# The token list of a mixture-of-experts layer: 64 indirect scatters issued from a loop with staging buffers, or written out and read in place

## What was changed

The loop over tiles, the copies to `addr_st` and `entry_st`, these buffers and the waits on the landings go. All 64 scatters are written out and read `addr` and `entry` themselves. The two semaphores that counted landings become one, on which SyncE waits for all 64 before it loads the list.

```diff
-        addr_st = [sb(f"addr_st{q}", [P, K], I32) for q in range(2)]
-        entry_st = [sb(f"entry_st{q}", [P, K, 2], I32) for q in range(2)]
...
-            for q in range(2):
-                sp.wait_ge((listed0, listed1)[q], 16 * K * (NT // 2))
+            sp.wait_ge(listed, 16 * K * NT)
             sp.dma_start(list_sb[:], list_dram.rearrange("(p b) w -> p b w", p=P)).then_inc(list_loaded, 16)
...
             pool.wait_ge(finals_step, F_ADDR)
-            def list_copy(t, q, wait):
-                if wait:
-                    pool.wait_ge((listed0, listed1)[q], 16 * K * (t // 2) if type(t) is int else 8 * K * (t - q))
-                pool.tensor_copy(addr_st[q][:], addr[:, bass.ds(t, 1), :]...).then_inc(entries_copied, 1)
-                pool.tensor_copy(entry_st[q][:]..., entry[:, bass.ds(t, 1)]...).then_inc(entries_copied, 1)
-            def list_scatter(t, q):
+            for t in range(NT):
                 for r in range(K):
-                    pool.indirect_dma_start(out=list_dram, out_offset=bass.IndirectOffsetOnAxis(ap=addr_st[q][:, r:r + 1], axis=0),
-                                            in_=entry_st[q][:, r, :], in_offset=None).then_inc((listed0, listed1)[q], 16)
-            list_copy(0, 0, False)
-            pool.wait_ge(entries_copied, 2)
-            list_copy(1, 1, False)
-            list_scatter(0, 0)
-            with pool.Fori(1, NT // 2) as k:
-                for q in range(2):
-                    t = 2 * k - 1 + q
-                    pool.wait_ge(entries_copied, 2 * t + 2)
-                    list_copy(t + 1, q, True)
-                    list_scatter(t, 1 - q)
-            pool.wait_ge(entries_copied, 2 * NT)
-            list_scatter(NT - 1, 1)
+                    pool.indirect_dma_start(out=list_dram, out_offset=bass.IndirectOffsetOnAxis(ap=addr[:, t, r:r + 1], axis=0),
+                                            in_=entry[:, t, r, :], in_offset=None).then_inc(listed, 16)
```

More of the change, by code:

```diff
@@ L329, in perceiver_block @@
         prefix_done = sem("prefix_done")
-        entries_copied = sem("entries_copied")
-        listed0 = sem("listed0")
-        listed1 = sem("listed1")
+        listed = sem("listed")
         list_loaded = sem("list_loaded")
@@ L558, in _ @@
             pool.wait_ge(finals_step, F_ADDR)
-            def list_copy(t, q, wait):
-                if wait:
-                    pool.wait_ge((listed0, listed1)[q], 16 * K * (t // 2) if type(t) is int else 8 * K * (t - q))
-                pool.tensor_copy(addr_st[q][:], addr[:, bass.ds(t, 1), :].rearrange("p o k -> p (o k)")).then_inc(entries_copied, 1)
-                pool.tensor_copy(entry_st[q][:].rearrange("p k w -> p (k w)").bitcast(F32), entry[:, bass.ds(t, 1)].rearrange("p o k w -> p (o k w)").bitcast(F32)).then_inc(entries_copied, 1)
-            def list_scatter(t, q):
-                for r in range(K):
-                    pool.indirect_dma_start(out=list_dram, out_offset=bass.IndirectOffsetOnAxis(ap=addr_st[q][:, r:r + 1], axis=0),
-                                            in_=entry_st[q][:, r, :], in_offset=None).then_inc((listed0, listed1)[q], 16)
-            list_copy(0, 0, False)
-            pool.wait_ge(entries_copied, 2)
-            list_copy(1, 1, False)
-            list_scatter(0, 0)
-            with pool.Fori(1, NT // 2) as k:
-                for q in range(2):
-                    t = 2 * k - 1 + q
-                    pool.wait_ge(entries_copied, 2 * t + 2)
-                    list_copy(t + 1, q, True)
-                    list_scatter(t, 1 - q)
-            pool.wait_ge(entries_copied, 2 * NT)
-            list_scatter(NT - 1, 1)
+            for t in range(NT):
+                for r in range(K):
+                    pool.indirect_dma_start(out=list_dram, out_offset=bass.IndirectOffsetOnAxis(ap=addr[:, t, r:r + 1], axis=0),
+                                            in_=entry[:, t, r, :], in_offset=None).then_inc(listed, 16)
             def sc_sem(q):
```

## The computation

```python
def _route(x2d, router_weight, e_bias):          # 2048 tokens, E = 16 experts, K = 4 of them for each token
    scores = jax.nn.sigmoid(x2d @ router_weight.T)
    ...                                          # two of four groups, then the top 4 experts
    tw = jnp.take_along_axis(scores, tidx, axis=1)
    return (tidx, tw / (jnp.sum(tw, -1, keepdims=True) + 1e-20) * 2.5)

def _moe_forward(h, ...):                        # h: 2048 x 512, each expert 512 -> 256 -> 512
    tidx, tw = _route(h, router_weight, e_bias)
    ...                                          # routed: sum over the 4 experts of tw * expert(h)
    shared = _mlp(h, sh_gate_w, sh_up_w, sh_down_w)
    return routed + shared

x = x + _L0_xattn_ref(_layernorm(x), ctx, ctx, mask)      # cross attention, 32 batches of 64 queries, 512 keys
x = x + _L0_attn_ref(_layernorm(x), Wq, bq, Wk, bk, Wv, bv)  # causal self attention
x = x + _L0_ffn_ref(_layernorm(x), ...)                   # the mixture of experts
```

## Where the time went without the edit

| what | value |
|---|---|
| median of three runs | 963.53 us |
| profiled execution: its time, its span | 960.78 us, 959.1 us |
| TensorE busy in the span | 878.1 us (92%) |
| GpSimd busy in the span | 341.5 us (36%) |
| TensorE busy and granted clock, 455 to 485 us | 30.00 of 30.00 us, 1.00 |
| the same, 515 to 545 us | 28.22 of 30.00 us, 1.00 |
| the same, 545 to 560 us | 6.13 of 15.00 us, 0.58 |
| twelve gate and up matmuls of a routed block, at 556.04 us and at 574.62 us | 5.12 us, 2.75 us |
| scatters of the list (L570) | 64, first at 427.4 us, last at 541.8 us, median 0.958 us, longest 2.042 us |
| load of one expert (1536 KB) | 6.7 us from issue to landing |

### Profiler output for the unedited kernel

The page is one execution under the profiler, slowest core; times in us unless marked ns, Lnnn a source line. Parts: engine busy times, 40 slices in busy tenths (PEclk is TensorE's granted clock), DMA queues, the critical chain, the costliest instruction groups (busy, mean ns, idle before and its releaser), DMA issues.

```text
span 959.1 us, 17280 instructions
## 1 busy us (share of the span) xinstructions
PE 878.1 (92%) x4244; PEld 644.0 (67%) x4245; DVE 491.6 (51%) x1258; ACT 351.6 (37%) x746; POOL 341.5 (36%) x477
## 2 busy tenths in 40 slices
PE   4899999999999987878999679999999999999984
PEld 1456666666656555657888568788787877877763
DVE  2656666766666666684334333363347333543350
ACT  2433333333333325211223233463357334543441
POOL 1000000000000000016565625767566755665542
PEclk9999999999999998799999989999999999999998
DMA  9966666666556650511112355687669856785633
GB/s 347 369 230 251 256 247 258 253 247 226 219 219 230 229 220 22 187 45 45 60 50 66 104 213 97 123 235 175 109 145 266 224 108 109 202 195 108 106 58 45
DMA packets 42198, 165.44 MB, mean 172 GB/s; under 512 B 7872, under 2 KB 8128, under 8 KB 35392
## 3 DMA queue, kind: packets, MB, share of 16 engines
q1 hardware_dynamic: 23104, 125.26, 35.8%
q0 software_dynamic: 19072, 39.93, 22.1%
HBM read 131.98 MB, written 33.18 MB: 172 GB/s over the span
## 4 chain that ended last, share of the span: by engine, by line
PE 67%; DMA 12%; issue 7%; POOL 6%; DVE 4%; ACT 2%; DVEq 1%; ACTq 0%; POOLq 0%; SPq 0%
PE psQ L1437 10%; PE psR L1437 9%; PE psO L1437 8%; PE psS L1336 6%; PE psO L1343 6%; PE psA L1317 5%; PE psQ L1329 5%; POOL list_dram L570 5%; PE psO L1329 5%; PE psR L1329 5%; DMA list_dram<-entry_st,addr_st 4%; DMA out_dram<-acc,idxs 3%; PE psB L1317 2%; DMA ctxT_sb<-in_ctxT_dram 2%; PE psO L1411 2%
## 5 line engine op out<-in xcount | busy, mean ns | idle before, releaser
L1437 PE MATMUL psQ<-wts,xh 128*128 (+1 forms) x432 | 141.9, 410 | 15.6 <-issue 8.1
L519 POOL TENSOR_TENSOR rstd<-veps,minus_half 128x1 f32<-128x1 f32 x48 | 26.3, 549 | 352.8 <-DVE veps L895 352.8
L1437 PE MATMUL psR<-wts,xh 128*128 (+1 forms) x432 | 140.3, 406 | 3.4 <-DVE wts L1281 1.9
L1437 PE MATMUL psO<-wts,h_hi_T 128*128 (+1 forms) x432 | 133.7, 391 | 4.1 <-DVE h_lo_T L1009 4.1
L598 POOL DMA_INDIRECT out_dram<-acc,idxs x76 | 122.0, 1605 | 38.7 <-POOL idxg L591 21.4
L1009 DVE TENSOR_TENSOR h_lo_T<-psB,h_hi_T 128x256 fp32r<-128x256 f32 x108 | 45.7, 423 | 129.6 <-ACT h_hi_T L768 129.6
L1437 PEld LDWEIGHTS psQ<-wts,xh 128*128 128x128 f32 x432 | 79.3, 193 | 34.6 <-issue 19.5
L1437 PEld LDWEIGHTS psO<-wts,h_hi_T 128*128 128x128 f32 x432 | 81.2, 188 | 21.7 <-DVE h_lo_T L1009 3.2
L1437 PEld LDWEIGHTS psR<-wts,xh 128*128 128x128 f32 x432 | 78.3, 191 | 19.2 <-issue 5.4
L1437 PE MATMUL psQ<-wts,xl 128*128 (+1 forms) x216 | 86.0, 398 | 0.0
L1437 PE MATMUL psR<-wts,xl 128*128 (+1 forms) x216 | 85.5, 396 | 0.0
(11 more groups left out here) (196 smaller groups left out, 1472.5 us busy)
## 6 DMA issues: line engine op xcount, KB each, us to landing
ctxT_sb<-in_ctxT_dram SPq DMA_DIRECT2D x16, 2048.0 KB, 7.9
ctx_sb<-in_ctx_dram SPq DMA_DIRECT2D x16, 2048.0 KB, 7.7
raw<-in_ew_dram SPq DMA_DIRECT2D x16, 1536.0 KB, 6.7
acc<-in_x_dram SPq DMA_DIRECT2D x16, 256.0 KB, 8.0
mask_sb<-in_mask_dram SPq DMA_DIRECT2D x32, 128.0 KB, 3.0
xn_dram<-xn SPq DMA_DIRECT2D x16, 256.0 KB, 4.3
xT_dram<-xT SPq DMA_DIRECT2D x16, 256.0 KB, 3.0
xraw<-xT_dram SPq DMA_DIRECT2D x16, 256.0 KB, 2.7
```

Of the source, the lines that this page charges most:

```text
L1437: ins = pe.matmul(ps[:], a[:, c], w(c), start=first and k == 0, stop=last and k == 3 * chunks - 1)
```

## Timing with the edit

New time over old: 0.9928, so faster.

The kernel with the change takes 955.12 us (median of 20 runs, 951.62 to 961.07), the kernel before 963.21 us on the same chip (20 runs, 957.68 to 967.21). The ratio is 0.9928 with a 95% interval from 0.9908 to 0.9949: about 8 us, faster by 0.7%. The profiled execution took 955.04 us, with a span of 953.4 us.

A forecast was written before the change was run, and what follows sets the result against it. GpSimd's list barely bounds the routed experts' start, TensorE's chain the rest. Idle time and clock give 11 to 12 us, the store's hold costs 2 to 3, leaving 9: 963.5 - 9 = 954.5 us, between 949 and 961.

The forecast's parts named there:

- GpSimd's list sets the start of the routed experts, but only just: Before the routed experts: TensorE works on shared experts until 544.1 us, then waits 8.18 us for the first gathered rows.
- 64 steps of 1.26 us end the scatters near 508 us, some 28 us or more earlier: GpSimd's list: without landing waits and copies, 64 back-to-back steps take 81 us, ending near 508 us instead of 543.
- A queue without landing waits might back up and make every scatter slow: GpSimd's scatters: each takes 2.04 + 0.30 us, list 34 us late, time about 997 us; slower by over 1%: chance 0.04.
- The list's load follows the store of output tile 13 in SyncE's queue, the gathers land well ahead of need: SyncE's queue: list loaded at 529.3 us instead of 543.9, gathers land well before 544, so 8.2 us of idle go.
- The last output store (256 KB), behind the load of expert 3's weights (1536 KB) in SyncE's queue, lands near 552 us and holds the first activation by 2 to 3 us: End of SyncE's stores: expert 3's load at 543.7 us now precedes the last store, holding ScalarE's first activation 2 to 3 us.
- The clock stays up once the idle stretch is gone: TensorE's first routed block: clock no longer falls to 0.58; matmuls take 2.75 us instead of 5.12, transposes about 1 us less.

## Looking back

### Why the prediction was right, and the one step that missed

The forecast was 954.5 us, the measured time 955.12 us, and the main cause is the one that it named. **The time fell because the token list is ready before TensorE needs it, so TensorE's wait of 8.18 us for the first rows of the routed experts is gone; what the dropped copies, loop and waits gave by themselves is at most 1.3 us by the interval of the run that follows.** With all copies, waits and the loop left out but the list held back by 30.6 us of small operations, the kernel took 963.71 us, as before (ratio 1.0013, 0.9986 to 1.0040); held back by 13.4 us only, it took 952.98 us (ratio 0.9918). So of 33 us saved on GpSimd about 8 are paid out, and the rest lies in slack.

- *GpSimd's list sets the start of the routed experts, but only just.* Right. TensorE's wait of 8.18 us for the first gathered rows is gone, and the first transpose follows the last shared matmul at once, at 545.45 us. The end of the shared experts was not moved forward (544.14 us before, 545.61 after).
- *64 steps of 1.26 us end the scatters near 508 us, some 28 us or more earlier.* Right: the last was issued at 510.17 us, and the list's scatters took 82.4 us instead of 115.3. How the saving splits was not forecast: with the landing waits alone put back the scatters took 103.3 us, and the kernel 952.14 us, so leaving out copies and loop would have been enough.
- *A queue without landing waits might back up and make every scatter slow* (the way to a slower kernel that the forecast named). It didn't: GpSimd's median for one scatter is 0.958 us as before, the longest 2.217 us. The landings did take longer, 6.2 us at the median instead of 2.1, but nobody waits for a single one any more. The Trainium skill, in "DMA: Bandwidth & Descriptors", section "Anatomy of one DMA", puts about 2 us of fixed cost on a DMA of GpSimd, most of it the confirmation of the write. By that reading a loop that waits for the landings of each tile pays this cost for each tile, and one without waits overlaps it. The trace agrees for the loop with waits, with 2.10 us from the start of a tile's last scatter to its landing; without waits the measured 6.2 us stand in place of the 2.
- *The list's load follows the store of output tile 13 in SyncE's queue, the gathers land well ahead of need.* Right for the load: 531.30 us, 0.56 us behind that store. The first four gathers were issued from 534.18 to 538.00 us and landed within 4.9 us, so by 542.9 us, 2.5 us or more before the first transpose.
- *The last output store (256 KB), behind the load of expert 3's weights (1536 KB) in SyncE's queue, lands near 552 us and holds the first activation by 2 to 3 us.* Right in date and size: it landed at 553.32 us, 6.95 us after its issue, and TensorE's wait behind this activation grew from 0.57 to 2.87 us, so by 2.30. With that store issued ahead of the load it landed in 2.5 us and the wait was 0.57 us again. But the load does not "now" come ahead of the store, as the forecast had it: it did so before (550.94 and 551.32 us). What is new is that the matmuls of the first block (128 entries of the list, TensorE's next work after the shared experts) end at 550.98 us, ahead of the landing; before they ended at 561.14 us, and ScalarE waited for them and not for the store. The Trainium skill, in "DMA: Bandwidth & Descriptors", section "Queues, rings and completion order", says that each DMA engine takes the descriptors of one ring in their order; the trace agrees, as the same 256 KB take 2.5 us without and 6.95 us with 1536 KB just in front.
- *The clock stays up once the idle stretch is gone.* This is the step that missed. It stayed up in the first block (its matmuls ran from 547.98 to 550.98 us, 3.0 us, before from 555.69 to 561.14 us, 5.45 us), but the hold by the store was itself a pause, and behind it the clock fell, to a mean of 0.66 between 555 and 560 us: the second block's twelve matmuls took 4.61 us instead of 3.01 before. The same came in two other kernels with this hold (4.55 and 4.47 us) and not in the one with the store issued first (3.02 us). These 1.6 us were not in the sum. The forecast counted the wait, and not what the wait does to the clock.

The sum as measured in the traces, up to the matmuls of the third block: from the end of the shared experts to the transposes of the first block's activated rows it took 18.01 us before (544.14 to 562.15) and 8.68 us after (545.61 to 554.29), a gain of 9.33 us, the store's hold already taken off. That is the forecast's 9 us. From there to the third block the changed kernel takes 1.56 us longer, the lower clock of the second block, which leaves 25.43 - 17.66 = 7.77 us. The two medians differ by 8.09 us. Behind the third block nothing is given back to speak of: 389.5 us remained to the end before, 390.1 after.

### What to carry to other kernels

When a side engine's chain is shortened, ask what the engine at its end does in the meantime: here the gain was bounded by the wait that it had there (8.18 us) and what its clock lost behind that wait, however much shorter the chain got. Then look for the next release that stands close behind the old one, here a small store queued behind a large load, and price it twice, as a wait and as the clock after it. A test of whether a chain still matters is to lengthen it by known amounts: within the slack nothing moves (here 13.4 us), beyond it the old time comes back (here 30.6 us).

### What the runs showed of the hardware

In three kernels TensorE's clock was lower behind the wait for the last output store. In the changed kernel this wait was 2.87 us, TensorE had 1.86 us of work between 550 and 555 us, and the next 5 us were granted a mean of 0.66. The next twelve matmuls took 4.61 us there, and 4.55 and 4.47 us in two other kernels with waits of 2.72 and 2.88 us; with 0.57 us, where the store was issued first, they took 3.02. In the kernel before, 8.18 us of idle time left 0.50 for the whole first block, the lower of the two levels (1.2 GHz of 2.4).

It did not happen every time. In the kernel with the list held back by 30.6 us a wait of 2.14 us stood at the same place, shortly after the clock had come up again, and the next twelve matmuls took 3.05 us. And a wait of 1.44 us near 720 us left the clock at 1.00 in one profile and was followed by a mean of 0.66 in another, where 0.20 us more of waiting stood just ahead of it. So a short pause may or may not be paid for twice.

The landing time of a scatter depended on how it was issued: the same 64 scatters landed in 2.1 us at the median when GpSimd stopped after every four until they had landed, and in 6.2 us when it did not, while GpSimd's own time for one was 0.958 us in both kernels. With the waits alone put back it was 2.1 us again.
